# Whole-graph transfers for the node features and the adjacencies of a two-layer graph network, and new engine programs for them

**Profile.** How to read it: one execution, slowest core, us unless ns; L and a number is a source line. 1 busy time by engine, 2 the same in 40 slices (tenths; PEclk the granted TensorE clock), 3 DMA queues, 4 the chain that set the end, 5 groups by cost and what they waited for, 6 DMA issues and landing times.

```text
span 124.9 us, 2483 instructions; the slowest of 8 cores (124.0 to 124.9 us)
## 1 busy us (share of the span) xinstructions
PE 118.7 (95%) x905; PEld 107.1 (86%) x905; DVE 80.6 (65%) x340; ACT 61.4 (49%) x117; POOL 19.6 (16%) x41
## 2 busy tenths in 40 slices
PE   5976999999999999999999999999999999999990
PEld 2366889999999999999897989999889889899990
DVE  0675889997593666784886498699588053055372
ACT  4040540657553694349766699052754334765200
POOL 5341013616500200030322000022030000000000
PEclk9999999999999999999999999999999999999999
DMA  3989999930000000000000000000000010000002
GB/s 89 193 190 309 304 338 321 325 136 0 5 0 0 0 3 5 0 3 0 5 0 0 0 0 0 5 0 0 0 0 8 0 37 5 0 0 19 28 0 84
DMA packets 4571, 7.53 MB, mean 60 GB/s; under 512 B 464, under 2 KB 3792, under 8 KB 4304
## 3 DMA queue, kind: packets, MB, share of 16 engines
q1 hardware_dynamic: 4272, 7.12, 19.1%
q10 hardware_dynamic: 288, 0.26, 0.7%
HBM read 6.86 MB, written 0.52 MB: 59 GB/s over the span
## 4 chain that ended last, share of the span: by engine, by line
PE 87%; DMA 6%; DVE 2%; SPq 1%; issue 1%; ACT 0%; DVEq 0%
PE wide_a L451 11%; PE wide_b L451 10%; PE up L330 10%; PE up L331 9%; PE up L332 9%; DMA adj_a<-in_adj 6%; PE wide_b L435 6%; PE wide_a L435 6%; PE up L424 3%; PE wide_a L373 3%; PE wide_a L495 3%; PE wide_b L495 3%; PE wide_b L373 3%; DVE xs_b L1109 2%; SPq L223 1%; PE wide_b L354 1%
## 5 line engine op out<-in xcount | busy, mean ns | idle before, releaser
L787 ACT ACTIVATE hid<-up,later 128x256 f32<-128x256 f32 (+1 forms) x64 | 36.3, 580 | 30.7 <-PE up L332 20.9
L451 PEld LDWEIGHTS wide_a<-raw_dn,hid 128*128 128x128 f32 x128 | 15.8, 192 | 0.6
L451 PE MATMUL wide_a<-raw_dn,hid 128*128 128x128 f32 x128 | 16.3, 275 | 0.0
L1109 DVE SCALAR_TENSOR_TENSOR xs_b<-wide_b,wsel_b,xs_b 128x128 f32<-128x128 f32 x30 | 8.5, 344 | 11.1 <-PE wide_b L451 11.0
L451 PEld LDWEIGHTS wide_b<-raw_dn,hid 128*128 128x128 f32 x120 | 14.6, 192 | 0.6
L451 PE MATMUL wide_b<-raw_dn,hid 128*128 128x128 f32 x120 | 15.0, 276 | 0.0
L276 POOL TENSOR_TENSOR rstd_a<-var_a,half 128x2 f32<-128x2 f32 x8 | 6.0, 748 | 32.7 <-DVE var_a L947 32.6
L1109 DVE SCALAR_TENSOR_TENSOR xs_a<-wide_a,wsel_a,xs_a 128x128 f32<-128x128 f32 x32 | 9.1, 343 | 2.4 <-PE wide_a L451 2.3
L276 POOL TENSOR_TENSOR rstd_b<-var_b,half 128x2 f32<-128x2 f32 x8 | 5.6, 697 | 27.5 <-DVE var_b L947 27.5
L435 PE MATMUL wide_b<-raw_0dn,hid 128*128 128x128 f32 x64 | 9.0, 277 | 0.0
L435 PE MATMUL wide_a<-raw_0dn,hid 128*128 128x128 f32 x64 | 8.9, 276 | 0.0
(11 more groups left out here) (229 smaller groups left out, 250.0 us busy)
## 6 DMA issues: line engine op xcount, KB each, us to landing
adj_a<-in_adj SPq DMA_DIRECT2D x2, 512.0 KB, 8.7
adj_b<-in_adj SPq DMA_DIRECT2D x2, 512.0 KB, 10.9
raw_up<-in_w1up SPq DMA_DIRECT2D x1, 1024.0 KB, 14.7
raw_dn<-in_w1dn SPq DMA_DIRECT2D x1, 1024.0 KB, 16.4
raw_0up<-in_w0up SPq DMA_DIRECT2D x1, 512.0 KB, 10.0
raw_0dn<-in_w0dn SPq DMA_DIRECT2D x1, 512.0 KB, 11.2
later<-in_later SPq DMA_DIRECT2D x1, 471.0 KB, 11.7
consts<-in_consts SPq DMA_DIRECT2D x1, 288.0 KB, 8.9
```

The costliest lines, as they stand in the source:

```text
L451: return mm(summed_in(g, u // PER_E1, t), hid[:, n % HELD, at], raw_dn[:, u * D:(u + 1) * D], start=start, stop=stop, skip_group_check=True)
L787: act(hid[:, n % HELD, at], up[n % 2][:, at], func, bias=col(bias, u, u + 1)).then_inc(hid_ok, 1)
L1109: last = v.scalar_tensor_tensor(xs[g][:, t], summed_in(g, e, t), wsel[g][:, t, e:e + 1], xs[g][:, t], ALU.mult, ALU.add)
```

**Starting point.**

| | before |
|---|---|
| time, median of 3 runs | 127.06 us (126.64 to 127.55) |
| profiled execution: its span on the slowest core | 124.9 us (cores 124.0 to 124.9) |
| granted clock of TensorE, mean of that core | 0.999 |
| TensorE busy (PE) | 118.7 us, 95% |
| VectorE busy (DVE) | 80.6 us, 65% |
| ScalarE busy (ACT) | 61.4 us, 49% |
| read by DMA | 6.86 MB |
| adjacency A, issue to landing | 2 transfers of 512 KB, median 8.7 us |
| adjacency B, issue to landing | 2 transfers of 512 KB, median 10.9 us |

**Reference program.**

```python
x = x + _L0_gnn_ref(_layernorm(x), adj, L0_gnn_weight, L0_gnn_bias)
x = x + _L0_ffn_ref(_layernorm(x), ...)             # 32 experts, H=32, the best one
x = x + _L1_gnn_ref(_layernorm(x), adj, nodemask, ...)  # sigmoid attention over adj
x = x + _L1_ffn_ref(_layernorm(x), ...)             # 8 experts, H=256, the best two

def _L0_gnn_ref(x, adj, weight, bias):
    adj_norm = adj / (jnp.sum(adj, axis=-1, keepdims=True) + EPS)
    h_neigh = jnp.einsum('bnm,bmf->bnf', adj_norm, x)
    h_concat = jnp.concatenate([x, h_neigh], axis=-1)
    h = jnp.einsum('bnk,ko->bno', h_concat, weight) + bias
    return jax.nn.relu(h)
```

**Change tried.** The x of a graph is loaded by one transfer of 256 KB and its adjacency by one of 1 MB; each has one semaphore, and both halves of `gather0` wait for the whole adjacency. The programs of GpSimd, TensorE, ScalarE and VectorE are put in a new order; no step is added, dropped or altered otherwise. The core of the diff, with the opening of the TensorE and VectorE programs:

```diff
-        x_in = [sems(f"x_in{h}") for h in range(HALVES)]
-        adj_in = [sems(f"adj_in{h}") for h in range(HALVES)]
+        x_in = sems("x_in")
+        adj_in = sems("adj_in")
...
-        def load_x(eng, g, h):
-            at = slice(h * HT, (h + 1) * HT)
-            load(eng, xs[g][:, at], x_d[g, :, at], x_in[h][g])
-
-        def load_adj(eng, g, h):
-            at = slice(h * HN, (h + 1) * HN)
-            load(eng, adj[g][:, :, at], adj_d[g][:, :, at], adj_in[h][g])
+        def load_x(eng, g):
+            load(eng, xs[g][:, :, :], x_d[g], x_in[g])
+
+        def load_adj(eng, g):
+            load(eng, adj[g][:, :, :], adj_d[g], adj_in[g])
...
-            load_x(eng, A, 0)
-            load_x(eng, A, 1)
-            load_x(eng, B, 0)
-            load_x(eng, B, 1)
-            load_adj(eng, A, 0)
-            load_adj(eng, A, 1)
+            load_x(eng, A)
+            load_x(eng, B)
+            load_adj(eng, A)
             load(eng, raw_0up[:, :], w0up_d, w0up_in)
             load(eng, later[:, 0:EARLY_N], later_d[:, 0:EARLY_N], early_in)
             load(eng, consts[:, :], consts_d[:, 0:CHOICE_N], choice_in)
-            load_adj(eng, B, 0)
-            load_adj(eng, B, 1)
+            load_adj(eng, B)
...
-                eng.wait_ge(adj_in[h][g], 16)
+                need(f"adj_in{g}", adj_in[g], 16)
...
             turn(0, A, 0)
             turn(0, A, 1)
             project0(A, 0)
+            turn(0, B, 0)
             project0(A, 1)
             project_own(A)
             gather0(A, 0)
-            turn(0, B, 0)
+            project0(B, 0)
             turn(0, B, 1)
-            project0(B, 0)
+            gather0(A, 1)
+            project0(B, 1)
             project_own(B)
-            gather0(A, 1)
             turn(1, A, 0)
-            project0(B, 1)
+            gather0(B, 0)
             route0(A, 0)
-            gather0(B, 0)
             gather0(B, 1)
             turn_choice0(A, 0)
             up_products(0)
...
-                    eng.wait_ge(x_in[h][g], 16)
+                    need(f"x_in{g}", x_in[g], 16)
...
             layer_stats(0, A, 0)
             layer_stats(0, A, 1)
+            layer_stats(0, B, 0)
             normed(0, A, 0)
             normed(0, A, 1)
-            layer_stats(0, B, 0)
+            normed(0, B, 0)
             layer_stats(0, B, 1)
             own(A)
-            normed(0, B, 0)
             normed(0, B, 1)
             aggregated(A, 0)
             layer_stats(1, A, 0)
-            own(B)
+            up0_rest(0)
             normed(1, A, 0)
             aggregated(A, 1)
             layer_stats(1, A, 1)
-            up0_rest(0)
             lo(1, A, 0)
             best_one(A, 0)
             normed(1, A, 1)
+            own(B)
             aggregated(B, 0)
...
```

More of the change, by code:

```diff
@@ L308, in _ @@
             bias_parts("b20", b20)
+            bias_parts("b21", b21)
             inv_std(1, B, 0)
-            bias_parts("b21", b21)
+            inv_std(1, B, 1)
             inv_std(2, A, 0)
-            inv_std(1, B, 1)
             inv_std(2, A, 1)
@@ L315, in _ @@
             inv_std(3, A, 1)
-            ratio(A)
             inv_std(2, B, 0)
             inv_std(2, B, 1)
+            ratio(A)
             inv_std(3, B, 0)
@@ L543, in _ @@
             turn(1, A, 1)
+            up_products(1)
             take_out(0)
-            up_products(1)
+            score_weights()
+            route0(A, 1)
             take_out(1)
-            route0(A, 1)
             up_products(2)
+            down0(0)
+            take_out(2)
             up_products(3)
-            take_out(2)
-            down0(0)
             down0(1)
+            take_out(3)
+            up_products(4)
             down0(2)
-            take_out(3)
-            score_weights()
-            up_products(4)
             take_out(4)
             up_products(5)
+            down0(3)
             take_out(5)
-            down0(3)
+            up_products(6)
+            down0(4)
             turn_choice0(A, 1)
-            up_products(6)
             take_out(6)
-            down0(4)
+            turn(1, B, 0)
             up_products(7)
+            down0(5)
             take_out(7)
             up_products(8)
-            down0(5)
+            down0(6)
             take_out(8)
-            down0(6)
+            up_products(9)
+            route0(B, 0)
+            take_out(9)
+            up_products(10)
             down0(7)
-            up_products(9)
-            up_products(10)
-            take_out(9)
             take_out(10)
+            up_products(11)
             down0(8)
-            turn(1, B, 0)
-            up_products(11)
             take_out(11)
@@ L582, in _ @@
             take_out(12)
-            route0(B, 0)
             up_products(13)
+            turn_choice0(B, 0)
             take_out(13)
+            down0(10)
             up_products(14)
+            down0(11)
             take_out(14)
-            down0(10)
             up_products(15)
-            down0(11)
             down0(12)
@@ L594, in _ @@
             down0(14)
+            turn(2, A, 0)
             down0(15)
-            turn_choice0(B, 0)
             turn(1, B, 1)
             up_products(16)
+            take_out(16)
             up_products(17)
-            take_out(16)
+            route0(B, 1)
             take_out(17)
-            turn(2, A, 0)
-            route0(B, 1)
+            project1(A, 0)
             up_products(18)
+            take_out(18)
+            up_products(19)
+            take_out(19)
             down0(16)
-            up_products(19)
             turn(2, A, 1)
-            take_out(18)
-            take_out(19)
-            project1(A, 0)
+            down0(17)
+            up_products(20)
             project1(A, 1)
-            up_products(20)
+            turn_choice0(B, 1)
             take_out(20)
+            up_products(21)
             first_score(A)
-            down0(17)
-            up_products(21)
+            down0(18)
             take_out(21)
-            down0(18)
+            up_products(22)
             down0(19)
+            down0(20)
+            take_out(22)
+            up_products(23)
             gather1(A, 0)
@@ L623, in _ @@
             gather1(A, 3)
[L624 to L627, removed]
             take_out(23)
-            down0(20)
-            down0(21)
-            down0(22)
             up_products(24)
             take_out(24)
+            down0(21)
+            up_products(25)
+            down0(22)
+            take_out(25)
+            up_products(26)
             down0(23)
-            up_products(25)
-            take_out(25)
+            take_out(26)
+            up_products(27)
+            take_out(27)
             down0(24)
[L638 to L644, removed]
             up_products(28)
@@ L647, in _ @@
             up_products(29)
-            turn(3, A, 1)
             take_out(29)
-            down0(27)
+            down0(25)
+            turn(3, A, 0)
             up_products(30)
             up_products(31)
+            turn(3, A, 1)
+            down0(26)
             take_out(30)
-            route1(A)
+            down0(27)
             take_out(31)
-            up_products(32)
-            up_products(33)
             down0(28)
             down0(29)
+            up_products(32)
             down0(30)
@@ L661, in _ @@
             down0(31)
+            up_products(33)
+            route1(A)
+            turn(2, B, 0)
             up_products(34)
+            up_products(35)
+            project1(B, 0)
             down1(32)
-            up_products(35)
-            turn(2, B, 0)
+            turn(2, B, 1)
+            down1(33)
             up_products(36)
-            project1(B, 0)
-            turn(2, B, 1)
             up_products(37)
+            project1(B, 1)
+            up_products(38)
+            down1(34)
@@ L670, in _ @@
             turn_weights1(A)
-            project1(B, 1)
-            down1(33)
             first_score(B)
-            down1(34)
-            up_products(38)
+            down1(35)
+            down1(36)
             up_products(39)
-            down1(35)
+            down1(37)
             gather1(B, 0)
             gather1(B, 1)
-            down1(36)
             gather1(B, 2)
             gather1(B, 3)
-            down1(37)
-            down1(38)
             up_products(40)
             up_products(41)
+            down1(38)
@@ L687, in _ @@
+            up_products(42)
+            up_products(43)
             down1(39)
-            bias_products(A)
-            up_products(42)
+            up_products(44)
+            up_products(45)
             down1(40)
+            up_products(46)
+            turn(3, B, 0)
+            turn(3, B, 1)
+            up_products(47)
             down1(41)
             down1(42)
[L693 to L697, removed]
@@ L698, in _ @@
-            route1(B)
[L699 to L704, removed]
+            route1(B)
+            bias_products(A)
```

(148 more changed lines are left out.)

**Forecast.** TensorE was taken to set the pace from about 18 us, so only the opening could move: +0.5 for the gather, -0.7 for filled idle time, -0.1 for B, together -0.3 us, giving 126.8 us, range 125.5 to 128.0.

**After the run.** The edit cost 1.4% of the run time.

| | before | changed |
|---|---|---|
| time, median of 4 runs | 127.09 us | 128.84 us (128.59 to 129.40) |
| ratio, 95% interval | | 1.0142 (1.0108 to 1.0176) |
| slowest core of the profiled execution | 124.9 us | 126.8 us |
| spans of all cores | 124.0 to 124.9 us | 122.9 to 126.8 us |
| TensorE busy on the slowest core | 118.7 us | 118.8 us |

What follows compares the result with a forecast made beforehand.

Steps and rivals of the forecast that it cites:

- A's products could hardly be ready before 10.6 us anyway: Opening, before the first gather: 0.9 us of B's statistics now precede A's normalisation, which had started at 5.8 us.
- the way to slower that was named: Both adjacencies land as the second halves did, 12.5 and 19.2 us, each wait in full: about 128.3 us.
- The idle time of TensorE that was to be filled there: Opening, to the end of the second graph's gather at 22.1 us: about 2.2 us idle, -0.7 us for what is filled.
- A's adjacency whole at about 11.2 us: Before the first gather: second half near 12.5 us, less 0.9 us of issues and some rate; gather 0.5 us later.
- The second graph's gather was forecast near 18 us: End of the opening: could start about 17.5 us (18.24 before) if adjacency B is whole; near 18 expected, -0.1 us.
- The order alone buys no time there: From about 18 us on: TensorE always busy, matmuls of L330 to L332 or L435 start 0.11 to 0.12 us apart; no gain.
- a higher rate from the rows of 8 KB: Adjacency loads in the opening: rows of 8 KB might lift the 149 GB/s of 5 to 6 us; gain only "some more".

**Why the prediction was wrong.**

A gain of 0.3 us was forecast, 126.8 us with a range of 125.5 to 128.0, and 128.84 us was measured.

**The main cause.** In the changed kernel TensorE stands idle for 1.1 to 3.1 us between the warming matmuls and the first transpose (0 to 1.2 us in the kernel before), and on about half of the cores, 18 of 32, the granted clock falls to 0.50 (1.2 GHz) during this idle time or just behind it, between 7.8 and 9.6 us, and comes back between 11 and 16 us. In 9 to 15 us such a core issued 26 matmuls where a core of the same execution at full clock (2.4 GHz) issued 55, and it ended at 126.8 us against 123.1. Cores at full clock had a median span of 123.0 us, about 1.4 us below the median core of the kernel before (124.4 us); cores with a mean clock of 0.973 had 126.8 us, and each of the four executions had one or more of them. With 26 warming matmuls for 13 and nothing else altered no core of 80 fell, and the ratio to the kernel before, taken in another session, was 0.997 (0.996 to 0.999) for 1.014, though x arrived as late as in the changed kernel and the first transpose came at 8.9 to 9.9 us. The Trainium skill, page "TensorE: Matmul & The Clock Gate", section "What's actually happening", says that a clock gate halves the array's clock when it has been idle and restores it with sustained work. The trace of the fallen cores agrees: 1.00 when the warming matmuls end, 0.50 after the idle time, 1.00 again after some microseconds of work. Which of the cores with idle time fall is not explained by its length alone.

**"A's products could hardly be ready before 10.6 us anyway."** The prediction saw that B's statistics had been put ahead of A's normalisation and counted this as free, since the gather would wait for the adjacency in any case. This is the step that failed: a later start of A's chain was priced by the gather's wait alone and so put at nothing. It is true of the gather and not of what stands before it: the same delay is idle time of TensorE ahead of the first transpose, and idle time of this engine has a second price. That price, 2.7 us on the slowest core, was in no term of the sum, nor in the way to slower that was named. B's statistics are one source of this idle time, 0.9 us, and not the larger one: on the slowest core x itself came 1.8 us later (first statistics at 5.70 us for 3.94). With them put back behind A's normalisation and x still whole the kernel took 129.87 us, ratio 1.017: the four cores on which x landed at 5.8 to 6.4 us all fell, the four with an early x did not. With the new programs and all transfers in halves, 20 of 80 cores fell to the lower clock where the kernel before had none of 144. The opening also came out later where the clock stayed up: the first expert product started at 22.0 to 22.9 us on such cores, at 21.1 to 22.0 us before, where 0.3 us less had been forecast. (The idle time of TensorE that was to be filled there, read as about 2.2 us, is 2.0 us: 15.11 us busy in 5.00 to 22.10 us.)

**x as one transfer was given no term.** This is the other half of the same miss. The first statistics used to start when 128 KB had landed, at 3.3 to 3.9 us; now they wait for 256 KB and start at 3.8 to 5.9 us. With x in halves again and the rest as changed they started at 3.3 to 4.0 us, and the ratio was 1.000: as many cores fell (45 of 80 for 18 of 32), but for a shorter time. The whole transfer took 3.1 to 5.2 us from issue to landing among the cores of one execution. The Trainium skill, page "DMA: Bandwidth & Descriptors", section "Why a DMA increments its semaphore by 16 and not by 1", says that the engines that share a transfer finish independently and the semaphore counts them all, so that a wait is over only with the last; no run here splits the landing by engine.

**The adjacency was sized about right.** Forecast: A's adjacency whole at about 11.2 us, for a gather 0.5 us later. Measured: issued at 1.65 us, landing 7.9 to 9.9 us later, so 9.5 to 11.6 us. In the new order this is hidden, and only one core in eight waited for it, 0.9 us. The second graph's gather was forecast near 18 us and started at 17.4 to 18.4 us on the cores at full clock. That the new order hides the wait matters: with the adjacencies whole and the old order the kernel took 129.58 us, ratio 1.015, with waits of up to 1.9 us before the first gather.

**"The order alone buys no time there" was wrong the other way.** The prediction took the stretch behind the opening as beyond improvement, since TensorE was busy throughout. From first expert product to last matmul the same matmuls, about 780, took 97.8 us for 99.8, and 97.8 us again with the new programs and the old transfers. A busy row of 20.00 us in 20.00 us had been taken as proof that nothing was to be gained. The spacing read beside it, 0.11 to 0.12 us "whoever its neighbour is", is an average of some starts: at 22.65 us of the kernel before L330 starts 0.03 us after its predecessor and L331 0.21 us after L330, and with weights of 512 columns the spacing is 0.23 us. A down product is shown for 0.275 us while the next may start 0.112 us after it, so a step that starts up to 0.16 us late leaves no idle time in the profile. In the kernel before, core 3 (start, length):

```profile
45.05 1.06 PE L435 MATMUL wide_b<-raw_0dn,hid 128*128 128x128 f32 x8
46.11 3.81 PE L495 MATMUL wide_a<-vals_a,sgm_a 128*128 128x129 f32 x32
```

and the same gather in the changed kernel:

```profile
47.44 0.28 PE L326 MATMUL up<-xt_h_b,w0up_l 128*128 128x256 f32 x1
47.56 3.73 PE L489 MATMUL wide_a<-vals_a,sgm_a 128*128 128x129 f32 x32
```

Eight products at 0.112 us after 45.05 end their slots at 45.95 us, and the next matmul starts at 46.11: 0.16 us lost with no idle shown, and 0.08 us more inside the gather. In the changed kernel it follows after 0.12 us. This is one place, worth 0.24 us; that the rest of the 2.0 us is made of such small waits is likely and was not traced.

**Net.** Starting with the kernel before: the new programs alone 0.997 (20 of 80 cores fell), with the adjacencies whole as well 1.000 (45 of 80), with x whole as well 1.014 (18 of 32, half of them to a mean of 0.973). The intervals of the first two overlap, so the adjacency's part in the new order is not resolved; x's part, which makes the falls long, is the large one. The three ratios come from three sessions, each against the kernel before in its own.

**What to carry to other kernels.**

Price an idle stretch of TensorE by the granted clock that follows it, and look at every core and not at the slowest alone: a wait that is free by the chain of waits can halve the clock of the next microseconds, and on 8 cores one unlucky core sets the time. When inputs are merged into larger transfers, ask first what starts on the first half of each; filler matmuls must reach up to the latest arrival and not to the typical one, and have their price on the cores where the data came early (here a median span of 124.5 us, for 123.0 us on the cores that kept the clock without them). Where TensorE is shown as wholly busy, compare starts of successive matmuls with the normal spacing before calling an order irrelevant.

**What the runs showed of the hardware that had not been expected.**

- Idle time alone does not tell whether the clock falls. In one execution of the kernel with x in halves a core idled 2.96 us and stayed at 1.00, while another idled 1.49 us and was at 0.50 from 10 us on.
- The low clock does not last equally long. With B's statistics moved back, the slowest core had 6 matmuls in 10 to 12 us and stayed at 0.50 from 10 until nearly 17 us; with 22 warming matmuls, the fallen core had 16 matmuls in 11 to 14 us, fell near 11 us and was back by about 14 us. That the thin work was the reason is a guess; it was not tried by itself.
- The same 256 KB transfer, issued at 0.7 us first in its queue, took 3.1 us on one core and 5.2 us on another of the same execution.
- The early rate was higher with x whole, and the rows of the adjacency made no difference that shows. In 4 to 7 us the eight cores moved 222 to 291 GB/s in the changed kernel and 185 to 276 in the three other runs with x whole. With x in halves they moved 139 to 216 GB/s in the kernel before, 126 to 220 with whole adjacencies alone, and 117 to 202 in the two others. The prediction had hoped for a higher rate from the rows of 8 KB. Why x in halves goes with the lower rate was not tried.
- The kernel before was not quite free of the fall either: 7 of 136 cores in the first session of experiments, none of 144 in the second.
